# A two-layer graph network: expert biases sent as single rows, with rows, keys and graph products in another order

### Which function is being tuned?

```python
# graph attention (4 heads of 64)
msg = xl[src] + xr[dst]
e = jnp.einsum('ehd,hd->eh', jnp.where(msg > 0, msg, NEG_SLOPE * msg), att)
alpha = softmax of e over the edges of each dst
out = jax.ops.segment_sum(alpha[..., None] * xl[src], dst, num_segments=n) @ W_up
# keys of the feature attention (16 heads of 64, 266 features)
dash = jnp.einsum('bhnd,md->bhnm', data * dn, proj)
stab = jnp.max(dash, axis=(-2, -1), keepdims=True)
# one expert; _llinear(x, W, b) is x @ W.T + b with sqrt(sum of squares + 1) put in front
a = jax.nn.silu(_llinear(x, W1, b1)[..., 1:])
s = a * _llinear(x, W3, b3)[..., 1:]
h = jnp.concatenate([_time(s), s], axis=-1)
return _llinear(h, W2, b2)
```

### What was edited?

The output bias of the big block and all three biases of the small block come as two single rows to one partition (`bias_row`), and GpSimd's `partition_broadcast` spreads them over the partitions at the end of a turn (`spread`). The loads for the next turn are issued by ScalarE in the middle of a turn. Each addition of a small bias becomes two, one for each half of the partitions. The first rows of the routed part are gathered during the shared expert, ahead of GpSimd's sums of squares there. The graph rows are multiplied with 64-wide operands into alternate halves of the partitions, where before a 128-wide operand padded with zeros was used; the memset of that pad goes. The key products alternate between heads of the lower and the upper 64 partitions. The first ten blocks of edges are gathered ahead of some memsets, and the late logit steps are spaced otherwise.

```diff
--- before.py
+++ after.py
...
         KMAX_U = HEADS * T // (2 * T)
+
+        def kmax_unit(u):
+
+            return 2 * (u // (2 * T)) + u % 2, u // 2 % T
+
         QK_GROUPS = 5
         V_GROUP_AT = {1: 5, 3: 6, 6: 7, 8: 8}
         LATE_GROUP = QK_GROUPS + len(V_GROUP_AT)
-        LATE_STEP_AT = {1 + n for n in range(4)} | {
-            8 + 47 * g // 5 + n for g in range(GROUPS_E - LATE_GROUP - 1) for n in (0, 1, 3, 4)}
+        LATE_STEP_AT = {2 + 10 * g + 2 * n for g in range(GROUPS_E - LATE_GROUP) for n in range(4)}
         v1_set, hmax_made, gdiag_made = sem("v1_set"), sem("hmax_made"), sem("gdiag_made")
         squared, squares_used = Steps(sem("squared")), sem("squares_used")
...
-                        h, t, p0 = u // T, u % T, DH * (u // T % 2)
+                        h, t = kmax_unit(u)
+                        p0 = DH * (h % 2)
                         bank = dring.produce(pe)
                         pe.matmul(bank[0:R, 0:M], k1_t[p0:p0 + DH, h // 2, tok(t)], proj[p0:p0 + DH, :],
                                   start=True, stop=True).then_inc(d_filled, 1)
...
-                        pe.wait_ge(xl_in, 16 * GH)
+                        pe.wait_ge(xl_in, 32)
                     bank = sring.produce(pe)
                     for pair in range(2):
-                        for h in (2 * pair, 2 * pair + 1):
-                            for a in range(T):
-                                ins = pe.matmul(bank[:, tok(pair)], xl_pad[:, a, h, :], probs_t[:, t % 2, a, h, :],
-                                                start=(h % 2 == 0 and a == 0), stop=(h % 2 == 1 and a == T - 1))
+                        for a in range(T):
+                            for side in range(2):
+                                h = 2 * pair + side
+                                ins = pe.matmul(bank[side * GD:(side + 1) * GD, tok(pair)],
+                                                xl_rows[:, a, h * GD:(h + 1) * GD], probs_t[:, t % 2, a, h, :],
+                                                start=(a == 0), stop=(a == T - 1))
                     ins.then_inc(s_filled, 1)
 
                 def attend(n):
...
+                pool.wait_ge(scratch_out, 64)
+                pool.wait_ge(gat_in, 48)
+                for b in range(2 * GB):
+                    gather_block(pool, b)
                 pool.wait_ge(logits_made, 1)
-                pool.wait_ge(scratch_out, 64)
                 pool.memset(eps_ratio[:], EPS_F * RATIO).then_inc(ratio_set, 1)
                 pool.memset(v1[:, :, :, DH:DH + 1], 1.0).then_inc(v1_set, 1)
...
                 pool.wait_ge(v1_set, 5)
-                pool.wait_ge(gat_in, 48)
-                for b in range(2 * GB):
-                    gather_block(pool, b)
                 pool.wait_ge(cells_made, 1)
-                pool.memset(xl_pad, 0.0).then_inc(xl_zero, 1)
                 for b in range(2 * GB, EB + SCATTER_LAG):
...
-                sp.wait_ge(xl_zero, 1)
-                for h in range(GH):
-                    sp.dma_start(xl_pad[:, :, h, h % 2 * GD:(h % 2 + 1) * GD],
-                                 xl_d.rearrange("(t p) d -> p t d", p=R)[:, :, h * GD:(h + 1) * GD]).then_inc(xl_in, 16)
+                for r0, n in ((0, 112), (112, R - 112)):
+                    sp.dma_start(xl_rows[r0:r0 + n], xl_d.rearrange("(t p) d -> p t d", p=R)[r0:r0 + n]).then_inc(xl_in, 16)
 
                 def load_split(to, rows, done):
 
...
+        picked = sb("picked", [P, D], scope=ffn)
+        small_rows = sb("small_rows", [SMALL, D], scope=ffn)
+        halves_of = sb("halves_of", [P, SMALL], scope=ffn)
+        small_place = sb("small_place", [P, AHEAD], I32, scope=ffn)
+        picked_in, small_in = sem("picked_in"), sem("small_in")
+
+        def gather(pool, to, index, done):
+
+            pool.indirect_dma_start(out=to[:], out_offset=None, in_=xn3_d,
+                                    in_offset=bass.IndirectOffsetOnAxis(ap=index, axis=0)).then_inc(done, 16)
+
         s12 = scope()
         x3_t = sb("x3_t", [P, K, N], scope=s12)
...
+                pool.wait_ge(tokens_out, 16 * (2 * T + 1))
+                pool.dma_start(node_of[:, 0, :, :], token_d[0:ROWS_BIG, :].rearrange("(j p) o -> p j o", p=BLK),
+                               allow_slow_non_contiguous=True).then_inc(nodes_in, 16)
+                for half in range(2):
+                    pool.dma_start(node_of[half * SMALL:(half + 1) * SMALL, 1, :, :],
+                                   token_d[ROWS_BIG:, :].rearrange("(j p) o -> p j o", p=SMALL),
+                                   allow_slow_non_contiguous=True).then_inc(nodes_in, 16)
+                pool.wait_ge(nodes_in, 48)
+                pool.wait_ge(xn3_out, 16)
+                gather(pool, picked, node_of[:, 0, 0, 0:1], picked_in)
+                gather(pool, small_rows, node_of[0:SMALL, 1, 0, 0:1], small_in)
                 n = 0
                 for m in range(K):
                     for at, cols in TOKEN_PIECES:
...
                         pool.tensor_tensor(sq_sum[:, at:at + cols], sq_sum[:, at:at + cols],
                                            hid_sq[:, at:at + cols], ALU.add).then_inc(squares_made, 1)
                         pool.wait_ge(squares_made, n)
-                pool.wait_ge(tokens_out, 16 * (2 * T + 1))
-                pool.dma_start(node_of[:, 0, :, :], token_d[0:ROWS_BIG, :].rearrange("(j p) o -> p j o", p=BLK),
-                               allow_slow_non_contiguous=True).then_inc(nodes_in, 16)
-                for half in range(2):
-                    pool.dma_start(node_of[half * SMALL:(half + 1) * SMALL, 1, :, :],
-                                   token_d[ROWS_BIG:, :].rearrange("(j p) o -> p j o", p=SMALL),
-                                   allow_slow_non_contiguous=True).then_inc(nodes_in, 16)
-                pool.wait_ge(nodes_in, 48)
 
             @block.sync
...
         small_sums = sb("small_sums", [P, 1], scope=s13)
         small_unit_t = sb("small_unit_t", [P, 2, 2, SMALL], scope=s13)
         small_sum = sb("small_sum", [1, SMALL], scope=s13)
-        small_b13 = sb("small_b13", [P, 2, QUARTER], scope=s13)
-        small_b2 = sb("small_b2", [P, HALF], scope=s13)
+        small_bias = sb("small_bias", [P, 2 * INTER + D], scope=s13)
+        bias_row = sb("bias_row", [1, 2 * INTER + 2 * D], scope=s13)
         small_out = sb("small_out", [P, HALF], scope=s13)
-        halves_of = sb("halves_of", [P, SMALL], scope=s13)
         place_f = sb("place_f", [P, AHEAD], scope=s13)
         upper_half = sb("upper_half", [P, 1], scope=s13)
-        small_place = sb("small_place", [P, AHEAD], I32, scope=s13)
         squares = sb("squares", [R, D], scope=s13)
         products = sb("products", [R, D], scope=s13)
...
                         body(i, False)
                 return turns
 
-            def load_big_biases(s, j):
+            def load_biases(s, j):
                 expert = s.value_load(expert_i[0:1, 0, bass.ds(j, 1)], min_val=0, max_val=NE1 - 1)
+                small_expert = s.value_load(expert_i[0:1, 1, bass.ds(j, 1)], min_val=0, max_val=NE1 - 1)
                 s.dma_start(b13[:], bias_rows[bass.ds(expert, 1), :, :]
                             .rearrange("e p c -> (e p) c")).then_inc(biases_in, 16)
-                s.dma_start(b2_b[:], a["expert_b2"][bass.ds(expert, 1), :].to_broadcast([P, D]))\
-                    .then_inc(biases_in, 16)
-
-            def load_small_biases(s, j):
-                expert = s.value_load(expert_i[0:1, 1, bass.ds(j, 1)], min_val=0, max_val=NE1 - 1)
-                for half in range(2):
-                    to = slice(half * SMALL, (half + 1) * SMALL)
-                    s.dma_start(small_b13[to].rearrange("p g c -> p (g c)"),
-                                a["expert_b13_halves"][bass.ds(expert, 1), half * INTER:(half + 1) * INTER]
-                                .to_broadcast([SMALL, INTER])).then_inc(small_biases_in, 16)
-                    s.dma_start(small_b2[to], a["expert_b2"][bass.ds(expert, 1), half * HALF:(half + 1) * HALF]
-                                .to_broadcast([SMALL, HALF])).then_inc(small_biases_in, 16)
+                s.dma_start(bias_row[:, 0:D], a["expert_bias_rows"][bass.ds(expert, 1), 2 * INTER:]).then_inc(rows_in_all, 16)
+                s.dma_start(bias_row[:, D:], a["expert_bias_rows"][bass.ds(small_expert, 1), :]).then_inc(rows_in_all, 16)
 
             @block.tensor
...
                 turn_small()
-                pe.wait_ge(places_made, 4)
+                pe.wait_ge(places_made, 1)
                 turn_loop(pe, routed)
                 for t in range(T - 1):
                     pe.wait_ge(second_added, t + 1)
...
 
-                    v.wait_ge(small_biases_in, 64 * i + 64)
+                    v.wait_ge(biases_spread, 2 * i + 2)
                     v.wait_ge(gu_filled, i + 1)
-                    v.tensor_tensor(small_gu[:].rearrange("p g c -> p (g c)"), bank_small[:],
```

(72 more changed lines are left out.)

### What did one profiled run look like?

The page is one execution under the profiler, slowest core; times in us unless marked ns, Lnnn a source line. Parts: engine busy times, 40 slices in busy tenths (PEclk is TensorE's granted clock), DMA queues, the critical chain, the costliest instruction groups (busy, mean ns, idle before and its releaser), DMA issues. The chain is left out here.

```text
span 1976.4 us, 22177 instructions
## 1 busy us (share of the span) xinstructions
PE 1829.1 (93%) x8594; PEld 1167.5 (59%) x8594; DVE 716.2 (36%) x1471; ACT 389.6 (20%) x715; POOL 632.3 (32%) x550
## 2 busy tenths in 40 slices
PE   7999999989999999999999999999997999989953
PEld 6466446444546776457777757676644765765631
DVE  5966003234414323553554464513100212122126
ACT  0000000002210001005666653110001212122122
POOL 0576871220000476777887200001600111011100
PEclk8999999999999999998999999999998999999986
DMA  9545123370710434323222360331323999999973
GB/s 349 169 101 133 2 44 107 80 217 0 287 47 0 114 98 134 91 57 83 53 54 46 79 166 1 142 137 41 103 71 96 343 378 386 398 388 376 398 224 89
DMA packets 110996, 300.50 MB, mean 152 GB/s; under 512 B 65290, under 2 KB 67963, under 8 KB 98773
## 3 DMA queue, kind: packets, MB, share of 16 engines
q1 hardware_dynamic: 30500, 224.83, 31.7%
q0 software_dynamic: 68160, 51.85, 11.9%
q10 hardware_dynamic: 12258, 22.76, 3.6%
HBM read 268.59 MB, written 30.32 MB: 151 GB/s over the span
## 5 line engine op out<-in xcount | busy, mean ns | idle before, releaser
L523 POOL DMA_INDIRECT table_d<-wring x85 | 174.5, 2053 | 116.2 <-DVE wring L595 54.2
L325 PE MATMUL bank<-wring,turned_a 128*125 128x512 f32 x480 | 207.6, 593 | 1.6 <-DVE turned_a L640 0.7
L325 PEld LDWEIGHTS bank<-wring,turned_a 128*125 128x125 f32 x480 | 89.6, 188 | 115.3 <-issue 113.9
L2133 PEld LDWEIGHTS bank<-picked_t,wring 128*128 128x128 f32 x1280 | 146.6, 195 | 9.8 <-issue 9.8
L2133 PE MATMUL bank<-picked_t,wring 128*128 128x128 f32 x1280 | 148.4, 279 | 2.4 <-issue 2.4
L341 PE MATMUL bank<-flat_d,wring 128*128 128x312 f32 (+1 forms) x512 | 135.0, 426 | 0.0
L899 POOL DMA_INDIRECT score_d<-wring x85 | 110.8, 1304 | 69.6 <-DMA score_d<-wring 47.2
L886 POOL DMA_INDIRECT wring<-xr_d,wring x85 | 114.3, 1345 | 25.9 <-issue 23.2
L341 PEld LDWEIGHTS bank<-flat_d,wring 128*128 128x128 f32 x512 | 96.7, 189 | 37.9
L886 POOL DMA_INDIRECT wring<-xl_d,wring x85 | 107.0, 1259 | 26.1 <-issue 25.5
L2140 PE MATMUL bank<-wring,small_t 128*64 128x256 f32 x640 | 78.5, 401 | 0.0
(11 more groups left out here) (432 smaller groups left out, 2898.8 us busy)
## 6 DMA issues: line engine op xcount, KB each, us to landing
wring<-in_experts SPq DMA_DIRECT2D x60, 2048.0 KB
wring<-in_L_Ws SPq DMA_DIRECT2D x6, 2048.0 KB
table_d<-eq_buf SPq DMA_DIRECT2D x2, 3072.0 KB, 30.0
score_d<-no_edge SPq DMA_DIRECT2D x2, 3072.0 KB, 33.1
wring<-table_d POOLq DMA_DIRECT2D x10, 610.4 KB, 7.2
b_b<-in_expert_b ACTq DMA_DIRECT2D x11, 512.0 KB
wring<-score_d SPq DMA_DIRECT2D x5, 1093.8 KB
wring<-pid_d ACTq DMA_DIRECT2D x17, 312.5 KB
```

The costliest lines, as they stand in the source:

```text
L325: ins = pe.matmul(bank[0:R, :], act_t[:, k, tok(t)], w[:, k * HALF:(k + 1) * HALF], start=(k == 0), stop=(k == chunks - 1))
L523: pool.indirect_dma_start(out=tables_d[b % 2], out_offset=bass.IndirectOffsetOnAxis(ap=edge_at[:, b:b + 1], axis=0), in_=edge_sums[:, b, : ...
L2133: ins = pe.matmul(put(n), w[:, k * HALF + c * P:k * HALF + (c + 1) * P], picked_t[:, k, :], start=(k == 0), stop=(k == K - 1))
```

### How fast was the old version?

| | before |
|---|---|
| median of 3 runs | 1981.04 us (1974.35 to 1991.47) |
| the profiled execution | 1978.25 us, span 1976.4 us |
| TensorE (PE) busy | 1829.1 us, 93% of the span |
| VectorE (DVE) busy | 716.2 us, 36% |
| GpSimd (POOL) busy | 632.3 us, 32% |
| ScalarE (ACT) busy | 389.6 us, 20% |
| bytes by DMA | 300.50 MB |

### What was expected?

The prediction took the routed turns to be bound by transfer queues 98% busy at 373 GB/s, with TensorE nearly as full. Savings of 24 + 8 + 11 + 6 = 49 us gave 1932 us, range 1910 to 1960.

### Faster or slower?

| | before | after |
|---|---|---|
| median | 1981.8 us of 4 runs (1974.35 to 1991.47) | 1914.74 us of 4 runs (1913.16 to 1917.35) |
| the profiled execution | 1978.25 us, span 1976.4 us | 1917.35 us, span 1915.5 us |
| bytes by DMA | 300.50 MB | 289.12 MB |

What follows compares the result with a forecast made beforehand.

Steps and rivals of the forecast that it cites:

- shorter routed turns: Routed loop: with fewer bias bytes, issued earlier, a turn falls from 38.66 to about 36 us; nine turns save 24 us.
- the first gather: Start of the routed part: the gather leaves the 10.46 us gap before the first turn, saving 8 us; GpSimd's square sums catch up.
- 64-wide graph rows: Graph part: two 64-wide halves run side by side, so half of the 22 us for 200 records goes, 11 us saved.
- the new order of the keys: Key products: the order may let them run side by side as the graph rows do, counted as 6 us saved.
- The prediction's own condition: Graph rows: the 11 us saving holds only if TensorE sets the pace there.
- The way to the other side: Routed turns: GpSimd's two broadcasts take some 36 us together, a turn 45 us, the kernel about 2015 us; chance of slower 0.04.

### Why was the prediction right on the direction and too small?

The prediction was 1932 us, from four terms of 24, 8, 11 and 6 us: shorter routed turns, the first gather, 64-wide graph rows, the new order of the keys. Measured were 1914.7 us, inside the range of 1910 to 1960 us; but the saving was 67 us for 49 us, and the terms missed in both directions. That the four came near 49 us together is luck: without the attention loop, which had no term, the two traces differ by 46.4 us, because the 10 us by which the term for the turns was too small largely made up for what the gather and the graph rows did not bring.

**The main cause is the bias broadcasts taken out of the DMA queues.** The kernel before loaded about 1.05 MB of biases a turn, the same rows once for every partition, beside 12.6 MB of expert weights. With the bias part of the change alone, the kernel took 1942.0 us against 1978.8 us, and its turns fell from 38.66 to 34.79 us, with TensorE never idle: 34.0 of the 60.9 us between the two traces. The reverse shows that the traffic is enough by itself: 0.92 MB of broadcasts a turn that nothing in the turn waited for, added to the changed kernel, brought it to 1954.9 us and its ten turns to 386.5 us, against 384.4 us before the change. The early issue counts as well: with the single rows issued at the end of the turn, a turn took 36.75 us and the kernel 1936.4 us. What the early issue would do for the old broadcasts was not run.

**The turns: right mechanism, wrong size, and this is the term that failed.** The prediction took 373 GB/s, the rate of the queues at 98% busy, as what they can move with fewer bytes too, and so expected turns of 35.8 us, held by transfers, and 24 us in all. But the rate was not fixed: without the broadcasts the queues moved 407 GB/s in the middle of the loop (388 GB/s before), the weights came in time, and TensorE's own work, which the prediction had put at 35.1 us, set the turn at 34.79 us. The ten turns lost 34.0 us, 10 us more than the term. Beside the broadcasts the weights cost more too: a MB of weights took 1.29% of the DMA engines' time in a window of 200 us before and 1.23% after, 1.24% with the single rows issued late, and 1.31% with spare broadcasts beside them. Why the weights' packets take longer then is not shown.

**The attention loop was missing from the sum.** It became 14.5 us shorter (218.1 to 203.6 us). VectorE works out the scores of the edges in steps that are placed between its work for the attention. The late ones of these steps were spaced so that VectorE four times reached a group of edges before GpSimd had gathered it, and waited 13.3 us in all; the attention's own work behind it waited, TensorE idled, and twice its granted clock fell with it: in two slices of 10 us it was 0.60 and 0.66 of full speed, so for a good part at 1.2 and not at 2.4 GHz, where the kernel after shows 1.00 from 930 us to the loop's end. With only the old spacing put back, the loop took 215.6 us and the kernel 1931.5 us. Over all traces the loop lasts 203.6 to 207.5 us with the new spacing and 213.8 to 218.1 us with the old, so the spacing carries some 10 us of it. The prediction gave the spacing no term.

**The first gather: 8 us forecast, nothing gained.** The stretch from the shared expert's last product to the first turn did shrink, by 6.0 us; it did not shrink more because ScalarE's five squares of the shared rows, 1.18 us each, hidden behind the gather before, now ended the gap. But the prediction said that GpSimd's sums of squares would catch up with the node lists loaded ahead of them, and they did not: these loads and the wait for the token scatter put the sums 18 us off, TensorE waited 7.50 us for them instead of 2.46 us, and the shared expert became 5.9 us longer. With this part alone undone the kernel took 1914.9 us, the same.

**The graph rows: 11 us forecast, 10.9 us measured in the products, and part of it given back.** Each of the five tiles fell from 4.47 to 2.29 us. The Trainium skill says on the page "TensorEngine Tiling (Array Packing)", section "Key Properties", that different tiles of the array can load weights and multiply in parallel; the trace agrees, by these two durations. But the attention loop now ended 22.4 us earlier (1106.96 for 1129.38), and GpSimd issued its last scatter of edge scores only 6.5 us earlier (1110.33 for 1116.82). The softmax waited 5.59 us for them, and its first products took 6.59 instead of 4.53 us after the idle time; the whole stretch is 2.3 us shorter (118.8 to 116.4 us). How much is given back differs from one execution to the next: in the run with the first gather put back the softmax products did not wait and the stretch took 108.7 us, so there nearly the whole term was gained. The prediction's own condition, that TensorE sets the pace there, did not hold in the kernel after.

**The keys: 6 us forecast, some 2 us measured in the products.** From start to start, eight key products take 2.90 to 2.93 us after and 3.01 to 3.23 us before in tiles without a stall, ten times. They can hardly go faster, because VectorE reads each of them out with a maximum, and eight maxima take 2.83 us. That the stretch became 8.2 us shorter, near the forecast, is luck again, as some 6 us of it come from stalls: before, VectorE waited 2.24 and 2.61 us for gathered edges at two of the four groups there, TensorE stood behind it, and its next products took 8.34 and 9.69 us in place of 7.13; after, the waits were 0.99 us and, at the last group, 2.41 us. The gathers come some 3 us sooner without the pad's 2.24 us memset and ahead of the logits' wait. That these gathers carry the stretch is read from the traces; it was not run apart.

**The way to the other side** did not come: the prediction's strongest rival was that GpSimd's two broadcasts of a turn take some 36 us together, and they took 1.30 and 2.30 us.

### What carries over to other kernels?

When transfer queues are full beside a busy engine, look for loads that carry the same row many times; send one row and spread it on an engine with time to spare. Price such a removal by what the other engine then allows, not by the average rate of the full queues, which here rose from 388 to 407 GB/s when the broadcasts went. A transfer that others wait for may only be where a full queue shows: to tell the two apart, add the same traffic where nothing waits for it. And where one engine's steps are placed between another's, give them the pace of what feeds them: here a step that came too soon held the engine it sat on, and through it left TensorE idle.

### What did the runs show of the hardware?

Spare broadcasts into 125 and 61 partitions held ScalarE at an issue for 24.48 us (15 to 28 us, nine times in the loop) and brought the kernel to 2097.4 us; the same into 112, 64 and 48 partitions were issued in 0.32 to 0.50 us, at 1954.9 us. The Trainium skill, on the page "DMA: Bandwidth & Descriptors", section "Why a DMA increments its semaphore by 16 and not by 1", says that a transfer is spread over the largest number of engines, up to 16, that divides the slowest dimension of both its sides, here the partitions. By that rule, as an estimate, 125 partitions would use 5 engines and 61 only one, but 112, 64 and 48 all 16. The two times agree with it; no row counts the engines.

The shares of the DMA packets summed to about 100% both at 388 GB/s before and at 407 GB/s after, so a full share did not tell how much could be moved. With the broadcasts beside them the weights' packets took 1.29 and 1.31% of the engines' time a MB, without them 1.23 and 1.24%.

GpSimd's broadcast of one row to 128 partitions took 1.30 us for 1024 and 2.30 us for 2048 f32 columns, in each of eleven uses.
